# Causal attention with a bias chained over heads: two short blocks of pass B share one exponential without a sum

## The edit

Pass B's eight blocks become seven steps: blocks 6 and 7 (256 and 128 columns) are filled side by side in one PSUM region and exponentiated by one activation of 384 columns without `accum_out`. VectorE sums its three stretches of 128 columns (`sum_b`), and GpSimd adds two of the three in `bias_of`. In the last head of each sequence no exponential of pass B has a sum, and there is no `sum_b`. The order of the blocks changes from 0, 7, 1, 6, 2, 5, 3, 4 to 0, (6, 7), 1, 5, 2, 4, 3. With seven steps, each unit's first step uses the same PSUM region as the last step of the unit before. The timetable gets the new durations and `sum_b` as a queue of its own.

```diff
-    B_ORDER = [0, 7, 1, 6, 2, 5, 3, 4]
+    B_STEPS = [(0,), (6, 7), (1,), (5,), (2,), (4,), (3,)]
+    NB = len(B_STEPS)
+    MERGED = 1
...
+    def steps_done(u, p):
+
+        u, p = divmod(max(0, u * TB + p + 1), TB)
+        return u * NB + min(p, NB)
...
             if kind == "exp_b":
-                busy = cols_b(key[1]) * 0.8333e-3 + 0.143
+                busy = cols_b(key[1]) * 0.8333e-3 + (0.05 if key[1] == MERGED or not goes_on(key[0]) else 0.143)
+                return busy, busy + 0.1
+            if kind == "sum_b":
+                busy = B_LONG[MERGED] * 1.0417e-3 + 0.06
                 return busy, busy + 0.1
...
         for x_ in range(UNITS + 2):
             for i in range(TB):
-                if 0 <= x_ - 2 < UNITS:
+                if 0 <= x_ - 2 < UNITS and i < NB:
                     main.append(("exp_b", (x_ - 2, i)))
                 if x_ < UNITS:
                     main.append(("exp_a", (x_, i)))
...
             def fill_b(u, p):
...
-                pe.wait_ge(s_exp_b, blocks_done(u, p - 2))
-                for c0 in range(base, end, WB)[::-1]:
...
+                pe.wait_ge(s_exp_b, steps_done(u, p - 2))
+                for j in B_STEPS[p]:
+                    base, end = at, at + (TB - j) * P
+                    for c0 in range(base, end, WB)[::-1]:
...
             def exp_b(u, p):
...
+                if p == MERGED + NET:
+                    act.wait_ge(s_sum_b, biased_count(u))
+                act.wait_ge(s_pv, values_done(u, p - NET))
+                act.wait_ge(s_b_filled, steps_done(u, p))
+                if p == MERGED or coords(u)[1] == NH - 1:
+                    engine.activation(att_t[:, ring:ring + end - base], scores[:, base:end], EXP, scale=SCALE).then_inc(s_exp_b, 1)
+                else:
+                    engine.activation(att_t[:, ring:ring + end - base], scores[:, base:end], EXP, scale=SCALE,
+                                      accum_out=col_sum[:, n, js[0]:js[0] + 1]).then_inc(s_exp_b, 1)
...
+            def sum_b(u):
+                ring = B_RING[MERGED]
+                dve.wait_ge(s_exp_b, steps_done(u, MERGED))
+                engine.tensor_reduce(three_sums[:, u % 2, 0:3], att_t[:, ring:ring + B_LONG[MERGED]].rearrange(
+                    "p (n c) -> p n c", c=P), AX.X, ALU.add).then_inc(s_sum_b, 1)
...
-                pool.wait_ge(s_exp_b, blocks_done(w, TB - 1))
+                pool.wait_ge(s_exp_b, steps_done(w, NB - 1))
+                pool.wait_ge(s_sum_b, biased_count(w))
                 pool.wait_ge(s_set_up, CASCADE)
+                ev = small(engine.tensor_tensor(col_sum[:, w % 2, 6:8], three_sums[:, w % 2, 0::2], three_sums[:, w % 2, 1::2], ALU.add))
```

More of the change, by code:

```diff
@@ L110, in block_kernel @@
     A_ORDER = [0, 7, 1, 6, 2, 5, 3, 4]
-    B_ORDER = [0, 7, 1, 6, 2, 5, 3, 4]
+    B_STEPS = [(0,), (6, 7), (1,), (5,), (2,), (4,), (3,)]
+    NB = len(B_STEPS)
+    MERGED = 1
     A_LONG = [(i + 1) * P for i in A_ORDER]
-    B_LONG = [(TB - j) * P for j in B_ORDER]
+    B_LONG = [sum(TB - j for j in js) * P for js in B_STEPS]
     def ring_places(long, n):
@@ L131, in pieces_done, with values_done @@
         return max(0, u * NP + c + 1)
+    def steps_done(u, p):
+        u, p = divmod(max(0, u * TB + p + 1), TB)
+        return u * NB + min(p, NB)
+    def values_done(u, p):
+        if u * TB + p < 0:
+            return 0
+        u, p = divmod(u * TB + p, TB)
+        return u * TB + sum(len(js) for js in B_STEPS[:p + 1])
     def blocks_done(u, i):
@@ L240, in load @@
             if last and q >= EARLY:
-                landed += (("fill_b", (UNITS - 1, TB - 1)),)
+                landed += (("fill_b", (UNITS - 1, NB - 1)),)
             return Stage("f_load", group * QUADS + q, after=landed)
@@ L389, in cols_b @@
         def cols_b(p):
-            return B_LONG[p]
+            return B_LONG[p] if p < NB else 0
         def work(kind, key):
@@ L397, in work @@
             if kind == "fill_b":
-                busy = cols_b(key[1]) * 0.42e-3 + 0.11
+                busy = cols_b(key[1]) * 0.42e-3 + 0.11 * len(B_STEPS[key[1]])
                 return busy, busy + 0.165
@@ L409, in work @@
             if kind == "exp_b":
-                busy = cols_b(key[1]) * 0.8333e-3 + 0.143
+                busy = cols_b(key[1]) * 0.8333e-3 + (0.05 if key[1] == MERGED or not goes_on(key[0]) else 0.143)
+                return busy, busy + 0.1
+            if kind == "sum_b":
+                busy = B_LONG[MERGED] * 1.0417e-3 + 0.06
                 return busy, busy + 0.1
             return ATTENTION[kind]
-        ATTENTION = dict(biased=(0.95, 1.0), log=(3.0, 3.05), parts=(0.8, 0.85), rows=(0.18, 0.25), rows_copy=(0.16, 0.22),
+        ATTENTION = dict(biased=(1.2, 1.25), log=(3.0, 3.05), parts=(0.8, 0.85), rows=(0.18, 0.25), rows_copy=(0.16, 0.22),
                          o_move=(0.34, 0.42))
@@ L424, in of_block, with step_at @@
             return divmod(k, TB)
+        def step_at(k):
+            u, p = divmod(k, TB)
+            return u, min(p, NB - 1)
         def pair_of(k):
@@ L444, in timetable @@
             "ACT": [main],
-            "PE": [[("fill_a", k) for k in pieces], [("fill_b", k) for k in blocks],
+            "PE": [[("fill_a", k) for k in pieces], [("fill_b", k) for k in blocks if k[1] < NB],
                    [("pv", (u, p)) for u, p in blocks if p % 2],
@@ L448, in timetable @@
             "DVE": [[("take", k) for k in pieces], [("rows_copy", x_) for x_ in range(1, UNITS + 1)],
-                    [("o_move", u) for u in range(UNITS)]],
+                    [("o_move", u) for u in range(UNITS)],
+                    [("sum_b", u) for u in range(UNITS) if goes_on(u)]],
             "POOL": [[(kind, x_) for x_ in range(1, UNITS + 1) for kind in ("log", "parts")],
@@ L472, in needs @@
                 if block(u, p) >= 2:
-                    yield "exp_b", of_block(block(u, p) - 2)
+                    yield "exp_b", step_at(block(u, p) - 2)
             elif kind == "pv":
                 u, p = key
-                yield "exp_b", key
+                yield "exp_b", step_at(block(*key))
                 if p == 1:
@@ L497, in needs @@
                     yield "pv", pair_of(block(*key) - NET)
+                    if key[1] == MERGED + NET and goes_on(key[0]):
+                        yield "sum_b", key[0]
             elif kind == "log":
@@ L506, in needs @@
                 yield "rows", key - 1
-                yield "exp_b", (key - 3, TB - 1)
+                yield "exp_b", (key - 3, NB - 1)
+                yield "sum_b", key - 3
+            elif kind == "sum_b":
+                yield "exp_b", (key, MERGED)
             elif kind == "rows":
@@ L530, in needs @@
                 if hh >= 2:
-                    yield "fill_b", ((hh - 2) * SLOTS + slot, TB - 1)
+                    yield "fill_b", ((hh - 2) * SLOTS + slot, NB - 1)
                 group, h = divmod(hh, NH)
@@ L557, in expected @@
                 t = expected("rows_copy", key - 1) + 0.8 + LEAD + LANDING
-            elif kind in ("take", "fill_a", "fill_b", "pv", "rows", "rows_copy", "o_move", "biased", "log", "parts"):
+            elif kind in ("take", "fill_a", "fill_b", "pv", "rows", "rows_copy", "o_move", "biased", "log", "parts", "sum_b"):
                 guessed[o] = engine_free["ACT"]
@@ L605, in due @@
                 t = start_of(("exp_b", of_block(k))) - HANDOVER if k < BLOCKS else start_of(main[-1]) + 10
+            elif kind == "sum_b":
+                t = start_of(("exp_b", (key, MERGED + NET))) - HANDOVER - work("sum_b", key)[1]
             elif kind == "o_move":
@@ L1023, in block_kernel @@
         col_sum = sb("col_sum", [P, 2, TB])
+        three_sums = sb("three_sums", [P, 2, 4])
         minus_half = sb("minus_half", [P, 4])
@@ L1172, in block_kernel @@
         s_exp_a, s_exp_b = signal("s_exp_a"), signal("s_exp_b")
+        s_sum_b = signal("s_sum_b")
         s_pv = signal("s_pv")
@@ L1210, in wait_bank @@
             elif kind == "attention":
-                pe.wait_ge(s_exp_b, BLOCKS)
+                pe.wait_ge(s_exp_b, UNITS * NB)
                 pe.wait_ge(s_max, UNITS * NP)
@@ L1250, in fill_b @@
                 qs, ks = q_stack[:, h % 2, slot, :], k_stack[:, h % 2, slot, :]
-                base, end = where(p)
-                j = B_ORDER[p]
+                at, _ = where(p)
                 if p == 0:
                     pe.wait_ge(s_shift[slot], 16 * (head(u) + 1))
-                pe.wait_ge(s_exp_b, blocks_done(u, p - 2))
-                for c0 in range(base, end, WB)[::-1]:
[L1257 to L1261, removed]
+                pe.wait_ge(s_exp_b, steps_done(u, p - 2))
+                for j in B_STEPS[p]:
+                    base, end = at, at + (TB - j) * P
+                    for c0 in range(base, end, WB)[::-1]:
+                        c1 = min(end, c0 + WB)
+                        engine.matmul(scores[:, c0:c1], ks[0:ROWS_B, j * P:(j + 1) * P],
```

(35 more changed lines are left out.)

## The program it belongs to

```python
for i in range(H):                                      # 16 heads, in order
    att = jnp.einsum('btd,bsd->bts', q_rot, k_rot) * scale
    if cascade_bias is not None:
        att = att + cascade_w[i - 1] * cascade_bias
    att = softmax(jnp.where(causal, -jnp.inf, att), axis=-1)
    out_i = jnp.einsum('bts,bsd->btd', att, v[:, i])
    cascade_bias = jnp.mean(att, axis=1, keepdims=True) # from all queries, per key
x = _layernorm(x + concat(out_i) @ Wproj)
x = _layernorm(x + moe(x))                              # expert argmax(x @ gate_w.T)
```

## Baseline

| | value |
|---|---|
| median of three runs | 3202.41 us (3202.25 to 3204.49) |
| profiled execution, its own time | 3202.95 us |
| its span | 3201.1 us |
| ScalarE (ACT) busy | 2972.9 us, 93% |
| TensorE (PE) busy | 2895.8 us, 90% |
| VectorE (DVE) busy | 2654.0 us, 83% |
| GpSimd (POOL) busy | 2049.8 us, 64% |
| granted TensorE clock, mean | 0.978 of full speed |

### Profiler output for the unedited kernel

The page is one execution under the profiler, slowest core; times in us unless marked ns, Lnnn a source line. Parts: engine busy times, 40 slices in busy tenths (PEclk is TensorE's granted clock), DMA queues, the critical chain, the costliest instruction groups (busy, mean ns, idle before and its releaser), DMA issues. The chain is left out here.

```text
span 3201.1 us, 93665 instructions
## 1 busy us (share of the span) xinstructions
PE 2895.8 (90%) x29668; PEld 1647.3 (51%) x29668; DVE 2654.0 (83%) x9765; ACT 2972.9 (93%) x8562; POOL 2049.8 (64%) x5434
## 2 busy tenths in 40 slices
PE   6899999999989989999999999999999998999955
PEld 3344444444545545556555544655555544555544
DVE  8677777777788888898989888889899888999675
ACT  3899999999999999999999999999999999999744
POOL 5577777776654666776665566677665654666347
PEclk9899999999999999999999999999999999999978
DMA  5433434333344434444453433544543433445355
GB/s 164 127 100 94 133 95 126 94 111 105 102 122 136 118 101 136 140 131 130 127 145 101 140 100 104 155 140 131 155 122 108 132 99 88 132 134 149 99 193 172
DMA packets 273807, 399.34 MB, mean 125 GB/s; under 512 B 57509, under 2 KB 173229, under 8 KB 273312
## 3 DMA queue, kind: packets, MB, share of 16 engines
q1 hardware_dynamic: 258064, 354.96, 37.8%
q0 software_dynamic: 14976, 37.34, 4.0%
q10 hardware_dynamic: 272, 1.05, 0.1%
HBM read 289.38 MB, written 104.40 MB: 123 GB/s over the span
## 5 line engine op out<-in xcount | busy, mean ns | idle before, releaser
L1440 ACT ACTIVATE att_a<-att_a,neg_max 128x128 f32<-128x128 f32 (+7 forms) x2048 | 1736.9, 849 | 47.5 <-DVE neg_max L1559 45.9
L1450 ACT ACTIVATE att_t<-scores 128x1024 f32<-128x1024 f32 (+7 forms) x2048 | 1471.4, 719 | 23.9 <-PE scores L1260 21.7
L1258 PE MATMUL scores<-q_stack,k_stack 102*128 102x512 bf16 (+3 forms) x3072 | 845.2, 331 | 132.4 <-ACT att_t L1450 116.0
L1276 PE MATMUL pv<-att_t,v_sb 128*32 128x256 f32 (+7 forms) x16384 | 720.7, 294 | 8.2 <-DVE o_sb L1597 5.8
L1559 DVE CUSTOM_DVE_ANT_0 att_a<-side,window 128x512 f32<-128x512 f32 (+3 forms) x1064 | 615.6, 585 | 118.8 <-ACT att_a L1440 46.6
L1559 DVE CUSTOM_DVE_ANT_0 att_a<-scores,window 128x512 f32<-128x512 f32 (+3 forms) x984 | 568.8, 584 | 126.3 <-ACT att_a L1440 46.1
L1276 PEld LDWEIGHTS pv<-att_t,v_sb 128*32 128x32 f32 x16384 | 429.7, 109 | 339.4 <-issue 193.0
L1450 ACT ACTIVATION_READ_ACCUMULATOR att_t<-scores 128x1 f32 x2048 | 570.7, 279 | 0.0
L1440 ACT ACTIVATION_READ_ACCUMULATOR att_a<-att_a,neg_max 128x1 f32 x2048 | 560.9, 274 | 0.0
L1245 PE MATMUL side<-k_stack,q_stack 99*128 99x512 bf16 (+3 forms) x1552 | 492.2, 334 | 30.8 <-DVE neg_max L1559 12.0
L1258 PEld LDWEIGHTS scores<-q_stack,k_stack 102*128 102x128 bf16 x3072 | 249.5, 98 | 491.5 <-ACT att_t L1450 320.3
(11 more groups left out here) (345 smaller groups left out, 4728.3 us busy)
## 6 DMA issues: line engine op xcount, KB each, us to landing
runner_r<-in_experts SPq DMA_DIRECT2D x137, 384.0 KB, 3.5
of_proj<-in_xt SPq DMA_DIRECT2D x49, 1024.0 KB
qk_parts<-of_proj SPq DMA_DIRECT2D x128, 384.0 KB, 2.8
q_stack<-qk_parts SPq DMA_DIRECT2D x256, 96.0 KB
k_stack<-qk_parts SPq DMA_DIRECT2D x256, 96.0 KB
q_stack<-qk_parts SPq DMA_DIRECT2D x256, 64.0 KB
k_stack<-qk_parts SPq DMA_DIRECT2D x256, 64.0 KB
head_out<-o_sb SPq DMA_DIRECT2D x252, 64.0 KB
```

Of the source, the lines that this page charges most:

```text
L1258: engine.matmul(scores[:, c0:c1], ks[0:ROWS_B, j * P:(j + 1) * P], qs[0:ROWS_B, j * P + c0 - base:j * P + c1 - base], start=True, stop=True)
L1276: made = engine.matmul(pv[32 * c:32 * c + 32, 0:2 * P].rearrange("p (n r) -> p n r", r=STRIP)[:, j:TB, :], lhsT, w[:, 0:TB - j, c * STRIP: ...
L1440: engine.activation(taken, taken, EXP, scale=-1.0, bias=neg_max[:, n, i:i + 1], accum_out=row_sum[:, n, i:i + 1]).then_inc(s_exp_a, 1)
L1450: engine.activation(att_t[:, ring:ring + end - base], scores[:, base:end], EXP, scale=SCALE, accum_out=col_sum[:, n, j:j + 1]).then_inc(s_ ...
```

## Measured

Change in run time: -0.49%.

| | before | changed |
|---|---|---|
| median | 3204.49 us (5 runs, 3202.25 to 3207.61) | 3188.34 us (5 runs, 3182.31 to 3190.97) |
| profiled execution: time, span | 3202.95, 3201.1 us | 3186.65, 3184.8 us |

The ratio is 0.9951, with a 95% interval of 0.9939 to 0.9963: the change saves 16 us, half a per cent. The prediction was 3150 us, with a range from 3132 to 3185.

A forecast was written before the change was run, and what follows sets the result against it. ScalarE was taken to set the pace (busy 778 of 800 us between 1600 and 2400 us). Saving 59 + 9 = 68 us gives 3202 - 68 = 3134 us; 16 us taken back gives 3150 us, range 3132 to 3185.

The forecast's parts named there:

- ScalarE's saving: Pass B's exponentials: 59 us from merging two blocks in 256 units, 9 us from sums dropped in last heads; together 68 us.
- The cost of one sum on VectorE: The new sum of 384 columns on VectorE: estimated at 0.5 us, 240 times, 120 us.
- What comes back: Allowance of 16 us against the saving, for late row maxima and fills, side work slipping to the end, and shared-region refills.
- VectorE close to full: VectorE, busy 713 of 800 us in the third stretch, would reach 95% of about 783 us, making row maxima late.
- Side work slipping into the tail: Side work would slip towards the end of the kernel; no size of its own, inside the 16 us taken back.
- a second full engine: TensorE, its work unchanged, would go from 755 of 800 us to 755 of 783, 96%; inside the 16 us.
- The PSUM region shared across the unit boundary: At the unit boundary only two exponentials of pass A remain to refill it, enough if TensorE is free; inside the 16 us.

## Looking back

### Why the prediction was right in direction and wrong in size

**ScalarE's saving: right.** The prediction took 68 us off ScalarE's row of exponentials (0.23 us per unit for the merged blocks, 0.09 us for each sum dropped in last heads). The traces show 70.9 us: pass B's exponentials cost 1292.9 us before and 1222.0 after, a merged activation 0.370 us against 0.250 + 0.357. The prediction's calculation from start distances held. The Trainium skill, "ScalarE: Activation LUTs", section "What ACT_TABLE_LOAD costs", gives an activation without pointer operands 186 ns + 0.833 ns per column and lets neighbours overlap by about 93 ns, which is an estimate of 413 ns for 384 columns. The trace has 370 ns, and the measurement decides.

**The cost of one sum on VectorE: right.** It was estimated at 0.5 us and holds the engine for 0.464 us, 111 us in all. The Trainium skill, "VectorE: DVE Perf Modes", section "Rules for kernel authors", says to expect `tensor_reduce` at the plain rate and to restructure where it is on the hot path. No run here compares its modes; what the trace shows is that 384 columns in fp32 take 0.464 us.

**What comes back: this step failed.** The prediction took back 16 us for late row maxima, late fills and deferred side work together. It was 55 us: 29 more of ScalarE's idle time in the attention, 24 more behind the last exponential, and 2 of other work. The mechanism was named (VectorE close to full), but the term was three times too small, and no row stood behind its 16 us. The prediction let 120 us of new work on VectorE nearly vanish in the 11% of its time that was free from 1600 to 2400 us. The engines were even less full than foreseen: VectorE was busy 92% of that stretch and not 95%, TensorE 95% and not 96%. The loss was larger all the same.

**The main cause of the small gain is VectorE's sum in the shortened attention.** With the sum taken out of the program and of the timetable the kernel took 3153.8 us instead of 3188.3, so 35 of the lost 55 us are the sum's. With the sum and the waits for it left out but every engine's order kept it took 3176.0 us. So 12 us come from executing the sum, and 22 lie between the orders of work that the timetable makes with and without it. The order with the sums has one late transfer at the start (ScalarE waits 11.3 us instead of 2.6; with the sum out of the timetable it is 3.0) and more expert tiles of the third group of four sequences behind the attention (eight instead of six). How much of the 22 us is chance of the order is bounded only by two samples, given below.

**Side work slipping into the tail: named, but not priced apart.** The last group's tokens are gathered for the experts once its routing is known. From that first gather to the end it takes 117 to 118 us in all eight kernels traced. From the start of the last exponential to that gather it took 64 to 65 us where at most one expert tile (a block of tokens that goes through one expert) of the group before was left, and 77 to 88 us where five to eight were. In the changed kernel eight were left, it took 88 us, and all of the 24 us lost behind the attention lie in this stretch; 19.5 us of its chain that ended last are work of the third group's experts. The number of tiles is not all: in the changed kernel with one constant of its timetable changed, eight tiles went with 79 us.

**TensorE: named as a second full engine, and no loss of its own is shown.** With one of the eight blocks left out of the product with the values, and the sum kept, TensorE was busy 57 us less (96 by the timetable's figures), and the kernel took 3181.7 us, 7 us less than the changed kernel. Another order alone gave as much.

**The PSUM region shared across the unit boundary: its price stays open.** The prediction gave it none of its own. ScalarE's waits for TensorE to fill a region ahead of a unit's first step of pass B grew from 11.9 to 26.9 us, which is half of the growth of ScalarE's idle time. They were 16.9 us with the sum out of the program and the timetable, 24.9 with the sum left out and the order kept. But the order alone moves them as much: the kernel before, which shares no region there, has 20.6 us in its other order, and the changed kernel 17.9. No run takes the sharing away.

**Another order of the same instructions moved the time by 4 and 7 us.** With one constant of the timetable changed (how late a piece of side work may make the attention), the kernel before took 3199.6 us and the changed one 3181.8. These are one other order each, so the scatter of orders may be wider.

**Still open: 20 us.** Without the sum the kernel is still 20 us above before minus ScalarE's 71: 8 us of waits, 12 of tail (six tiles left). TensorE's unchanged work in an attention shorter by 62 us, GpSimd's extra addition with the longer time assumed for it, the new step order and the shared region may each have a part. TensorE's relief was tried with the sum only.

### What to carry to other kernels

When an engine at 97% hands work to one at 89%, do not take the receiver's free time as room: price its loss together with the donor's shorter row. Here the same 240 sums on VectorE cost 15 us when they were added to the kernel before, and 35 us in the kernel whose ScalarE row was shorter by 71 us. Count the work that is fitted into the holes (here the experts' tiles) and see whether it still ends ahead of the main loop; what does not moves behind the loop. Where an order is computed from assumed durations, a new item can cost twice, once as time and once as the order made for it. Keeping the order and leaving the item out tells the two apart, as far as the scatter between orders allows.

### What the runs showed of the hardware that was not expected

The recorded length of an activation was no measure of its cost here. Pass A's exponentials have a mean record of 849 ns before and 816 after, and their accumulator reads 274 and 241, though nothing about them changed. The mean distance from start to next start without a wait is 0.759 us in both. Inside one trace the record of 896 columns in pass A goes from 1.05 us at 1513.8 us to 1.23 at 2761.96, with 1.03 and 1.02 us to the next activation, so the records overlap more:

```profile
1513.80 1.05 ACT L1477 ACTIVATE att_a<-att_a,neg_max 128x896 f32<-128x896 f32 x1
1514.73 0.21 ACT L1477 ACTIVATION_READ_ACCUMULATOR att_a<-att_a,neg_max 128x1 f32 x1
1514.83 0.82 ACT L1490 ACTIVATE att_t<-scores 128x768 f32<-128x768 f32 x1
```

```profile
2761.96 1.23 ACT L1477 ACTIVATE att_a<-att_a,neg_max 128x896 f32<-128x896 f32 x1
2762.89 0.39 ACT L1477 ACTIVATION_READ_ACCUMULATOR att_a<-att_a,neg_max 128x1 f32 x1
2762.98 0.47 ACT L1549 ACTIVATE runner_r<-scores 128x128 f32<-128x128 f32 x1
```
